# Expert rows gathered in float32 into five 8 KB slots, with the up half lifted by ScalarE

## What was changed

The buffers become five slots of 8 KB per partition that hold the row as float32, so the DMA no longer casts. VectorE multiplies the float32 down half by xn and sums the product in the same instruction. ScalarE, instead of summing, copies the up half into one of six bfloat16 buffers, from which TensorE reads. A slot is free when both VectorE and ScalarE have read it; one of the six small buffers is free when TensorE has read it. The gelu now waits for VectorE's sum.

```diff
--- before.py
+++ after.py
@@ -18,7 +18,8 @@
 PKH = 8
 NKEYS = 256
 NEXP = 65536
-NG = 12
+NF = 5
+NU = 6
 GS = 2
 
 
@@ -108,7 +109,9 @@
     bias = sb("bias", [128, 2048], BF16)
     att = sb("att", [128, 8 * 384], BF16)
     prob, probT, pT = att[:, 0:1536], att[:, 1536:3072], att[:, 0:2048]
-    gb = sb("gb", [128, NG * 2 * D], BF16)
+    gf = sb("gf", [128, NF * 2 * D], F32)
+    gb = gf.bitcast(BF16)
+    ub = sb("ub", [128, NU * D], BF16)
     xl3, xt3 = gb[:, 0:3072], gb[:, 3072:6144]
     prob3, probt3 = gb[:, 6144:12288], gb[:, 12288:18432]
     diag = sb("diag", [128, 2 * GS * 128], BF16)
@@ -161,7 +164,7 @@
     keys_in = ring("keys_in", 4)
     x_in = ring("x_in", 3)
     mask_in = ring("mask_in", 2)
-    g_in = ring("g_in", NG)
+    g_in = ring("g_in", NF)
     y_out = ring("y_out", 3)
     warm_ok = tally("warm_ok")
     rel_ok = tally("rel_ok")
@@ -210,7 +213,7 @@
     top_ok = tally("top_ok")
     fi_ok = tally("fi_ok")
     dot_ok = tally("dot_ok")
-    hid_ok = tally("hid_ok")
+    lift_ok = tally("lift_ok")
     gelu_ok = tally("gelu_ok")
     diag_ok = tally("diag_ok")
     up_ok = tally("up_ok")
@@ -342,12 +345,12 @@
                 elif g == 0:
                     take("U0", "U1")
                 for s in range(GS * g, GS * (g + 1)):
-                    b = (64 * q + s) % NG
+                    b = (64 * q + s) % NU
+                    w.wait_ge(*lift_ok.at((q, s)))
                     for half in range(2):
                         m = e.matmul(psU[:, 512 * half:512 * (half + 1)],
                                      diag[:, 128 * (s % (2 * GS)):128 * (s % (2 * GS) + 1)],
-                                     gb[:, 2048 * b + 1024 + 512 * half:
-                                        2048 * b + 1024 + 512 * (half + 1)],
+                                     ub[:, 1024 * b + 512 * half:1024 * b + 512 * (half + 1)],
                                      start=(s == 0), stop=(s == 63))
                     m.then_inc(*up_ok.up((q, s)))
             elif what == "xT":
@@ -590,14 +593,15 @@
             if what == "slot":
                 if t == NQT:
                     continue
-                b = (64 * t + k) % NG
-                gd = gb[:, 2048 * b:2048 * b + 1024]
-                w.wait_ge(*dot_ok.at((t, k)))
-                e.activation(out=gd, in_=gd, func=AF.Copy,
-                             accum_out=hid[:, k:k + 1]).then_inc(*hid_ok.up((t, k)))
+                n = 64 * t + k
+                w.wait_ge(*g_in[n % NF].at((t, k)))
+                if n >= NU:
+                    w.wait_ge(*up_ok.at(divmod(n - NU, 64)))
+                lift(ub[:, D * (n % NU):D * (n % NU + 1)],
+                     gf[:, 2048 * (n % NF) + 1024:2048 * (n % NF + 1)], lift_ok, (t, k))
                 if k % GS == GS - 1:
                     g = k // GS
-                    w.wait_ge(*hid_ok.at((t, k)))
+                    w.wait_ge(*dot_ok.at((t, k)))
                     if t > 0:
                         w.wait_ge(*diag_ok.at((t - 1, g)))
                     e.activation(out=act[:, GS * g:GS * (g + 1)], in_=hid[:, GS * g:GS * (g + 1)],
@@ -699,12 +703,14 @@
         for what, t, k in work(DVE_AT, DVE_1ST, DVE_EARLY):
             if what == "slot":
                 if t < NQT:
-                    b = (64 * t + k) % NG
-                    gd = gb[:, 2048 * b:2048 * b + 1024]
+                    b = (64 * t + k) % NF
+                    gd = gf[:, 2048 * b:2048 * b + 1024]
                     w.wait_ge(*g_in[b].at((t, k)))
                     w.wait_ge(*xn_ok.at(t + 2))
-                    e.tensor_tensor(out=gd, in0=gd, in1=xn[:, D * (t % 2):D * (t % 2 + 1)],
-                                    op=AO.mult).then_inc(*dot_ok.up((t, k)))
+                    e.scalar_tensor_tensor(out=gd, in0=gd, scalar=1.0,
+                                           in1=xn[:, D * (t % 2):D * (t % 2 + 1)],
+                                           op0=AO.mult, op1=AO.mult,
+                                           accum_out=hid[:, k:k + 1]).then_inc(*dot_ok.up((t, k)))
                 q, g = (t, k // GS - 1) if k >= GS else (t - 1, 64 // GS - 1)
                 if k % GS == 0 and q >= 0 and not (t == NQT and k >= GS):
                     w.wait_ge(*gelu_ok.at((q, g)))
@@ -903,12 +909,13 @@
         for q in range(NQT):
             for s in range(64):
                 n = 64 * q + s
-                b = n % NG
+                b = n % NF
                 w.wait_ge(*fi_ok.at((q, "head", s // 8) if q == 0 and s < 16 else (q, s // 16)))
-                if n >= NG:
-                    w.wait_ge(*up_ok.at(divmod(n - NG, 64)))
+                if n >= NF:
+                    w.wait_ge(*dot_ok.at(divmod(n - NF, 64)))
+                    w.wait_ge(*lift_ok.at(divmod(n - NF, 64)))
                 e.indirect_dma_start(
-                    out=gb[:, 2048 * b:2048 * (b + 1)], out_offset=None, in_=expd[:, :],
+                    out=gf[:, 2048 * b:2048 * (b + 1)], out_offset=None, in_=expd[:, :],
                     in_offset=IndirectOffsetOnAxis(
                         ap=fi[:, 64 * (q % 2) + s:64 * (q % 2) + s + 1], axis=0)
                 ).then_inc(*g_in[b].up((q, s), 16))
```

## The computation

```python
x = x + attention(layernorm(x))              # 16 heads, window 256
xn = rmsnorm(layernorm(x))                   # D = 1024
s1, i1 = top_k(sim1, 8); s2, i2 = top_k(sim2, 8)
all_sc = s1[..., :, None] + s2[..., None, :]
fs, pk = top_k(all_sc, 8)                    # 8 of 64 pairs, for 8 heads
fi = take(i1 * 256 + i2, pk)                 # 64 expert numbers per token
wd = expert_down[fi]; wu = expert_up[fi]     # 64 rows of 1024 float32 each, twice
hidden = gelu(einsum('btd,bthkd->bthk', xn, wd), approximate=False) * relu(fs)
x = x + einsum('bthk,bthkd->btd', hidden, wu)
```

## The kernel as it stood

| | before |
|---|---|
| median of 3 runs | 3373.22 us |
| the profiled execution's own time, its span | 3372.67 us, 3371.1 us |
| ScalarE busy | 2046.0 us (61%) |
| TensorE busy | 1709.7 us (51%) |
| VectorE busy | 1677.6 us (50%) |
| GpSimd busy | 1055.6 us (31%) |
| DMA engines, mean rate of bytes landed | 170 GB/s |
| HBM read | 1111.92 MB |
| chain that ended last | DMA 44%, ScalarE 16%, VectorE 15%, issue 14%, TensorE 10% |

### Profiler output for the unedited kernel

How to read it: one execution, slowest core, us unless ns; L and a number is a source line. 1 busy time by engine, 2 the same in 40 slices (tenths; PEclk the granted TensorE clock), 3 DMA queues, 4 the chain that set the end, 5 groups by cost and what they waited for, 6 DMA issues and landing times.

```text
span 3371.1 us, 41997 instructions; the slowest of 8 cores (3361.5 to 3371.1 us)
## 1 busy us (share of the span) xinstructions
PE 1709.7 (51%) x12016; PEld 933.5 (28%) x12016; DVE 1677.6 (50%) x4436; ACT 2046.0 (61%) x3753; POOL 1055.6 (31%) x1053
## 2 busy tenths in 40 slices
PE   6545555544455554555455455454555445555323
PEld 4423222322233222322232223222332223232100
DVE  3546364463634546355463644636355463544632
ACT  3484765847567485664847557485674856658443
POOL 1333233332333333333332323323233333333331
PEclk9776777767677675776767677676776757767555
DMA  9999999999999999999999999999999999999998
GB/s 171 174 167 171 171 169 174 168 173 169 167 174 166 174 169 169 173 169 173 168 173 170 168 174 169 173 169 169 173 169 174 170 173 171 168 170 168 172 169 143
DMA packets 157334, 572.56 MB, mean 170 GB/s; under 512 B 17840, under 2 KB 18224, under 8 KB 155952
## 3 DMA queue, kind: packets, MB, share of 16 engines
q0 software_dynamic: 151056, 550.57, 100.6%
q1 hardware_dynamic: 6048, 19.31, 1.7%
HBM read 1111.92 MB, written 8.39 MB: 332 GB/s over the span
## 4 chain that ended last, share of the span: by engine, by line
DMA 44%; ACT 16%; DVE 15%; issue 14%; PE 10%; DVEq 1%; POOL 0%; ACTq 0%; POOLq 0%
DMA gb<-expd,fi 44%; ACT gb L596 6%; DVE gb L706 4%; ACT att L654 3%; ACT L654 3%; PE psU L347 2%; DVE idx L831 2%; PE psA L551 2%; PE psB L319 2%; ACT att L587 1%; DVE val L827 1%; DVE diag L720 1%; PE psT L496 1%; PE psA L484 1%; DVE hw L711 1%
## 5 line engine op out<-in xcount | busy, mean ns | idle before, releaser
L910 POOL DMA_INDIRECT gb<-expd,fi x1024 | 1041.6, 1017 | 2277.6 <-PE psU L347 2041.4
L596 ACT ACTIVATE gb<-gb 128x1024 bf16<-128x1024 bf16 x1024 | 1080.0, 1055 | 1020.7 <-DVE gb L706 1019.8
L347 PE MATMUL psU<-gb,diag 128*128 128x512 bf16 x2048 | 776.5, 520 | 756.5 <-DVE diag L720 714.9
L706 DVE TENSOR_TENSOR gb<-gb,xn 128x1024 bf16<-128x1024 bf16 x1024 | 700.5, 690 | 875.1 <-DMA gb<-expd,fi 839.8
L347 PEld LDWEIGHTS psU<-gb,diag 128*128 128x128 bf16 x2048 | 219.8, 120 | 1135.7 <-issue 1079.2
L496 PE MATMUL psT<-ident,att 128*128 128x128 bf16 x720 | 82.2, 272 | 475.0 <-ACT att L587 383.2
L720 DVE TENSOR_TENSOR diag<-ident,hw 128x256 bf16<-128x256 bf16 x512 | 217.9, 426 | 90.5 <-DVE hw L711 86.8
L711 DVE TENSOR_TENSOR hw<-act,wall 128x2 f32<-128x2 f32 x512 | 80.2, 157 | 273.5 <-ACT act L603 273.1
L603 ACT ACT_TABLE_LOAD x150 | 192.4, 1283 | 19.6 <-ACT gb L596 0.8
L496 PEld LDWEIGHTS psT<-ident,att 128*128 128x128 bf16 x720 | 57.9, 120 | 517.5 <-issue 517.5
L596 ACT ACTIVATION_READ_ACCUMULATOR gb<-gb 128x1 f32 x1024 | 194.9, 190 | 0.0
(11 more groups left out here) (150 smaller groups left out, 2434.4 us busy)
## 6 DMA issues: line engine op xcount, KB each, us to landing
gb<-expd,fi POOLq DMA_INDIRECT x1024, 27.4
xr<-xh SPq DMA_DIRECT2D x18, 512.0 KB, 10.5
out<-xr SPq DMA_DIRECT2D x16, 512.0 KB, 9.8
wp<-wpd POOLq DMA_DIRECT2D x4, 1024.0 KB, 78.7
wk<-wkd POOLq DMA_DIRECT2D x8, 256.0 KB, 28.1
wv<-wvd POOLq DMA_DIRECT2D x2, 1024.0 KB, 44.2
wo<-wod POOLq DMA_DIRECT2D x2, 1024.0 KB, 56.9
wq<-wqd POOLq DMA_DIRECT2D x4, 256.0 KB, 8.3
```

The source lines that it names most:

```text
L347: m = e.matmul(psU[:, 512 * half:512 * (half + 1)], diag[:, 128 * (s % (2 * GS)):128 * (s % (2 * GS) + 1)], gb[:, 2048 * b + 1024 + 512 * ...
L596: e.activation(out=gd, in_=gd, func=AF.Copy, accum_out=hid[:, k:k + 1]).then_inc(*hid_ok.up((t, k)))
L706: e.tensor_tensor(out=gd, in0=gd, in1=xn[:, D * (t % 2):D * (t % 2 + 1)], op=AO.mult).then_inc(*dot_ok.up((t, k)))
L910: e.indirect_dma_start(out=gb[:, 2048 * b:2048 * (b + 1)], out_offset=None, in_=expd[:, :], in_offset=IndirectOffsetOnAxis(ap=fi[:, 64 * ( ...
```

## A guess before measuring

The prediction took transfers to set the pace before, and lost ring depth to cost 15 us per tile, 240 us in sixteen, with 65 us given back by cheaper transfers: 3371 + 240 - 65, rounded to 3540 us, range 3330 to 3780.

## On the chip

The kernel now needs 3.1% more time.

The changed kernel took 3477.25 us (median of 4 runs, 3473.14 to 3484.59) against 3373.34 us before in the same runs: a ratio of 1.0311, interval 1.0299 to 1.0324. It is about 104 us slower.

What follows compares the result with a forecast made beforehand.

Steps and rivals of the forecast that it cites:

- the transfers set the pace before, at 100.6% of the span: Kernel before: gathers keep all 16 DMA engines taken throughout, 1,024 gathers in 3371 us, one per 3.2 us.
- dropping the cast makes a gather up to a few per cent cheaper, 65 us in all: All gathers: without the cast, a transfer 2% cheaper gives back about 65 us.
- every stall over some 8 us empties a ring of five: Five buffers, one or two being read: longer stalls leave the DMA engines empty, time a full queue never gives back.
- Three places were named, 15 us per tile in all: Attention 5 us, top-k some 4 us, and the two normalizations 3 us each, per tile.
- Attention, ScalarE-bound, 5 us: Attention stretch: 3.45 us per slot over 19 slots, 0.25 us above the transfers, 5 us per tile.
- Top-k, VectorE-bound, 4 us: Top-k stretch: VectorE's longer product adds 8 us over 14 slots, fills the stretch and lengthens it by some 4 us.
- The two normalizations, 3 us each: Stalls at the two normalizations of each tile, put at 3 us each.
- The added 240 us: Whole kernel: the losses of 15 us per tile, over sixteen tiles.
- The length of the operation: VectorE's product: from 690 ns to about the 1279 ns of the float32 operation of the same kind.

## Review

### Why the prediction was right in its direction and bounds, and too high in its size

The forecast was 3540 us, slower at 0.76, in a range of 3330 to 3780. The kernel took 3477.25 us: slower by 104 us, where 167 were forecast. Step by step:

**The main cause, shown.** Two things together cost the 104 us. The product that also sums takes VectorE 1224 ns where the plain product took 690 ns, so in the seventeen slots with the top-k searches and the layernorm behind them (50 to 66) VectorE needs 3.72 us per slot against 3.1 us of a gather (1.05 MB read at 338 GB/s), and falls 10.5 us or 3.4 gathers behind. Five slots cannot hold these waiting rows, the one being read and enough gathers under way as well, so the DMA engines run nearly empty once per tile, and a tile takes 210.9 instead of 203.7 us. Either half alone is harmless. With VectorE summing only half the columns (691 ns), five float32 slots took 3368.2 us, against 3369.11 us for the kernel before beside it. With the full sum at 1224 ns but ten slots of cast rows, the kernel took 3374.19 us; with six such slots 3419.68, and with five 3469.83.

**That the transfers set the pace before, at 100.6% of the span: right.** The three kernels whose queue stayed full (the one before, the one that sums half the columns, and the one with ten cast slots) took 3368 to 3374 us, with 690, 691 and 1224 ns for VectorE's operation. The Trainium skill, HBM Reference, section "Specifications (TRN2)", puts a core's share at about 358 GB/s when both cores of an HBM domain stream. The 332 GB/s read over the span here lie below that and near it; no run here used fewer cores, so this is not tested.

**That dropping the cast makes a gather up to a few per cent cheaper, 65 us in all: wrong.** The term was read from packet times, 21 against 20.3 GB/s per engine. A full queue of uncast rows kept the engines busy 97.0% of the span at 333 GB/s read, a full queue of cast rows 100.6% at 332. The packets do look some 3.6 points shorter, yet no more of them pass. The term came out as nothing: the kernel with five float32 slots and the half sum took 0.9992 of the time before, between 0.9973 and 1.0011, where 0.98 was forecast for the transfers alone.

**That every stall over some 8 us empties a ring of five: right as a mechanism, wrong in its size and in where it strikes.** The lag of 10.5 us cost 7.2 us per tile, so the ring absorbed some 3 us of it and not 8. That fits the kernel with the half sum, whose lag of 3.4 us cost nothing. Three places were named, 15 us per tile in all, and 7.2 were measured.

- Attention, ScalarE-bound, 5 us: wrong. It was to run at 3.45 us per slot; it ran at 3.14 (62.8 us for 20 slots), the pace of the transfers, and got shorter than the 67.5 us of before. The starting figure was too high: 3.75 us per slot was read from one window of 15 us, and over all twenty slots the kernel before took 3.38. In that window ScalarE, busy 13.68 of 15 us, also had to wait for VectorE's product and to read an accumulator in each slot. Before, the slow pace there was no limit, since it was made up behind it (slots 38 to 50 in 32.5 us).
- Top-k, VectorE-bound, 4 us: right, and undersized. The stretch grew from 46.8 to 53.2 us, 6.4 us. The operation's 0.53 us more in 14 slots are 7.5 us, and VectorE was already so full that nearly all of it came through.
- The two normalizations, 3 us each: wrong as terms of their own. The second one (slots 42 to 46) took 12.3 us against 13.2 before. The wider stretch (38 to 50) did grow, from 32.5 to 37.4 us, but it took 37.8 us with the half sum too, where nothing was lost. The first stands right behind the top-k stretch; its time is part of the one lag of 10.5 us, and there the DMA engines run nearly empty: they moved 193 GB/s over 11 us, where the stretch before had 330.

**The sum.** The added 240 us should have been about 108 (7.2 us in 15 tiles), and the 65 given back should have been nothing. The two errors pull in opposite ways: without the 65 the forecast would have been 3611 us, 134 us too high and not 63. That part of its nearness is luck. The range, 450 us wide, would have held either way.

The length of the operation was taken from a float32 row of the same kind, 1279 ns; it was 1224. The reason given, float32, does not explain it: the same operation on bfloat16 took 1224 ns too. How long a plain product on float32 rows would take, no run shows. The Trainium skill, VectorE: DVE Perf Modes, section "The perf-mode tier table", gives tensor_tensor on bfloat16 in SBUF twice the rate of float32. The trace fits this in part: the plain bfloat16 product took 690 ns, and a float32 addition of as many columns 1.22 us, but with one operand in PSUM; no run has it with all of them in SBUF.

### What to carry to other kernels

When transfers set the pace, size the ring by the longest lag of its readers: add up, over consecutive slots, what the slowest reader needs beyond the time of a transfer, and divide by that time. Here 10.5 us over 3.1 us is 3.4 slots, on top of what must be in flight: five slots lost 7.2 us per tile, or 2.3 gathers, so some seven or eight would have covered it (an estimate; with cast rows, six took 3419.68 and ten 3374.19 us). Count every engine that frees a slot, and what it waits for: here ScalarE's copy stood behind a wait of 6.78 us for VectorE. An engine that is busy 64% of the span can still be the one that empties the queue, so look at its densest stretch (45.61 of 53 us here). And judge a transfer's cost by bytes moved at a full queue, not by packet times.

### What the runs showed that was not expected

- The multiply with a running sum takes 1224 ns for 128x1024 with bfloat16 in and out, the same as with float32 rows, against 690 ns for the plain bfloat16 product. With 512 columns of float32 it takes 691 ns.
- The busy share of the DMA engines is no measure of room. Full queues showed 100.6% with the cast and 97.0% without, at 332 and 333 GB/s read. With five cast slots, where the DMA engines ran half empty for 10 us of every tile, the queue still showed 97.4%.
- A sixth slot of cast rows was worth 50 us, a little more than the time of a gather (3.1 us) at each of 15 tile ends, 46 us.
